# A recommendation tower on one core: the row numbers for the one-hot lookups are spread by TensorE, and the compares write an accumulator

## The diff under test

The broadcast loads of the ids are gone. Two small loads bring the ids of all hot tables, VectorE turns them into floats once, and for each unit TensorE multiplies one column of an identity, broadcast, with them: that puts a table's 256 ids on all partitions of a PSUM bank, and ScalarE copies them to `ids_b`, now float. The bank is one of the two that the layers had; the layers of all but the last two chunks use a single bank. The plan puts lookups between the gram products and between the groups of the layers, where they stood in blocks. Each compare has a second operation that adds zero and an accumulator that writes a sum for each partition to `found`, which nothing reads.

```diff
-    BEHIND, WITH_TURNS, AHEAD_OF_MLP, IN_MLP = 10, 4, 8, 4
+    IN_GRAM, WITH_TURNS, AHEAD_OF_MLP, IN_MLP = UNIT_STEPS[0] + 1, 10, 7, 14
...
-            plan += spread(turns(2 * c)[:-1], late) + turns(2 * c)[-1:] + early[:4] + grams(2 * c) + early[4:]
...
-        plan += behind + spread(turns(2 * c + 1), with_turns)
+            plan += spread(turns(2 * c)[:-1], late) + turns(2 * c)[-1:] + spread(grams(2 * c), in_gram)
+        plan += spread(turns(2 * c + 1), with_turns)
         if c:
-            plan += before_mlp[:4] + [("split_high", c - 1)] + before_mlp[4:6] + [("split_low", c - 1)] + before_mlp[6:]
-            plan += mlp(c - 1, 1) + in_mlp[:2] + mlp(c - 1, 2) + in_mlp[2:] + mlp(c - 1, 3)
+            plan += before_mlp[:1] + [("split_high", c - 1)] + before_mlp[1:4] + [("split_low", c - 1)] + before_mlp[4:]
+            for n, group in enumerate(mlp_groups(c - 1)):
+                plan += group + in_mlp[2 * n:2 * n + 2]
...
-        plan += ahead + grams(2 * c + 1) + [("dense_split", c)]
+        plan += spread(grams(2 * c + 1), ahead) + [("dense_split", c)]
...
+            def show_ids(c, u):
+                unit = units_to(c, u)
...
+                if unit:
+                    pe.wait_ge(ids_out, unit)
+                for j, t in enumerate(UNITS[u]):
+                    of, at = (alone_f, c) if t == IDS_ALONE else (ids_f, (t - IDS_FIRST) * CHUNKS + c)
+                    r = of.shape[0]
+                    last = nc.tensor.matmul(ps_ids[:, j, :], pick[0:r, at:at + 1].to_broadcast([r, P]), of[:],
+                                            start=True, stop=True)
+                last.then_inc(ids_shown, 1)
...
+            def take_ids(c, u):
+                unit, many = units_to(c, u), len(UNITS[u])
+                act.wait_ge(ids_shown, unit + 1)
+                if unit >= IDS_BUFS:
+                    act.wait_ge(hot_ready, unit_end(*unit_list[unit - IDS_BUFS]))
+                copy(ids_b[0:VP, unit % IDS_BUFS, 0:many, :], ps_ids[0:VP, 0:many, :]).then_inc(ids_out, 1)
...
                 nc.vector.tensor_scalar(onehot[0:VP, n % OH_BUFS, 0:many, :], ids_b[0:VP, unit % IDS_BUFS, 0:many, :],
-                                        row_no[UNIT_STEPS[u]][0:VP, s:s + 1], None, ALU.is_equal).then_inc(hot_ready, 1)
+                                        row_no[UNIT_STEPS[u]][0:VP, s:s + 1], 0.0, ALU.is_equal, ALU.add,
+                                        accum_out=found[0:VP, n % OH_BUFS:n % OH_BUFS + 1]).then_inc(hot_ready, 1)
```

More of the change, by code:

```diff
@@ L30 @@
 LATE_STEPS = 5
+IDS_AHEAD = 4
+IDS_FIRST, IDS_LAST, IDS_ALONE = 3, 18, 20
 def group_features(group):
@@ L149, in mlp, with mlp_groups @@
         return [("mlp", c, 3, 0, k) for k in range(M2)]
+    def mlp_groups(c):
+        return ([[("mlp", c, 1, m, k) for k in slices] for m in range(M1)]
+                + [[("mlp", c, 2, m, k) for k in range(M1)] for m in range(M2)] + [mlp(c, 3)])
     MLP_GROUPS = M1 + M2 + 1
-    EARLY = UNIT_STEPS[0]
-    BEHIND, WITH_TURNS, AHEAD_OF_MLP, IN_MLP = 10, 4, 8, 4
+    IN_GRAM, WITH_TURNS, AHEAD_OF_MLP, IN_MLP = UNIT_STEPS[0] + 1, 10, 7, 14
     plan = []
@@ L159, in build @@
         late, ahead = hot_items(c, -LATE_STEPS) if c else [], hot_items(c + 1, 0, -LATE_STEPS)
-        early, ahead = ahead[:EARLY + 1], ahead[EARLY + 1:]
+        in_gram, ahead = ahead[:IN_GRAM], ahead[IN_GRAM:]
+        with_turns, ahead = ahead[:WITH_TURNS], ahead[WITH_TURNS:]
+        before_mlp, ahead = ahead[:AHEAD_OF_MLP], ahead[AHEAD_OF_MLP:]
+        in_mlp, ahead = ahead[:IN_MLP], ahead[IN_MLP:]
         if c == 0:
@@ L164, in build @@
             plan += first[:6] + spread(turns(0), first[6:])
-            plan += grams(0) + [("low", 7)] + early + [("low", 8)]
+            plan += grams(0) + [("low", 7)] + in_gram + [("low", 8)]
         else:
-            plan += spread(turns(2 * c)[:-1], late) + turns(2 * c)[-1:] + early[:4] + grams(2 * c) + early[4:]
[L168 to L171, removed]
-        plan += behind + spread(turns(2 * c + 1), with_turns)
+            plan += spread(turns(2 * c)[:-1], late) + turns(2 * c)[-1:] + spread(grams(2 * c), in_gram)
+        plan += spread(turns(2 * c + 1), with_turns)
         if c:
-            plan += before_mlp[:4] + [("split_high", c - 1)] + before_mlp[4:6] + [("split_low", c - 1)] + before_mlp[6:]
-            plan += mlp(c - 1, 1) + in_mlp[:2] + mlp(c - 1, 2) + in_mlp[2:] + mlp(c - 1, 3)
+            plan += before_mlp[:1] + [("split_high", c - 1)] + before_mlp[1:4] + [("split_low", c - 1)] + before_mlp[4:]
+            for n, group in enumerate(mlp_groups(c - 1)):
+                plan += group + in_mlp[2 * n:2 * n + 2]
         else:
             plan += [("w1", k) for k in slices] + before_mlp + in_mlp
-        plan += ahead + grams(2 * c + 1) + [("dense_split", c)]
+        plan += spread(grams(2 * c + 1), ahead) + [("dense_split", c)]
     c = CHUNKS - 1
@@ L186, in build @@
     plan += [("mlp", c, 1, m, k) for k in slices for m in range(M1)] + mlp(c, 2) + mlp(c, 3)
+    shown_at = {}
+    for c, u in unit_list:
+        n = hot_number[c, u, 0]
+        shown_at[hot_steps[max(n - HOT_AHEAD - IDS_AHEAD, 0)]] = ("ids", c, u)
+    plan = [each for item in plan for each in
+            ([shown_at[item[1:]]] if item[0] == "hot" and item[1:] in shown_at else []) + [item]]
     def slice_rows(k):
@@ L216, in build @@
         onehot = sb("onehot", [P, OH_BUFS, 2, CHUNK], F32R)
-        ids_b = sb("ids_b", [P, IDS_BUFS, 2, CHUNK], I32)
+        ids_f = sb("ids_f", [P, CHUNK], F32R)
+        alone_f = sb("alone_f", [CHUNKS, CHUNK], F32R)
+        found = sb("found", [P, OH_BUFS], F32)
+        ids_b = sb("ids_b", [P, IDS_BUFS, 2, CHUNK], F32)
+        pick = sb("pick", [P, P], F32R)
         sizes = sorted(set(UNIT_STEPS))
@@ L223, in build @@
         pairs = sb("pairs", [P, KP, CHUNK], F32)
+        ids_i, alone_i = pairs[:, 0, :].bitcast(I32), pairs[0:CHUNKS, 1, :].bitcast(I32)
         x_hi = sb("x_hi", [P, KP + 1, CHUNK], F32R)
@@ L252, in build @@
         ps_gram = [psum(f"ps_gram{n}", [P, 512]) for n in range(2)]
-        ps_mlp = [psum(f"ps_mlp{n}", [P, 512]) for n in range(2)]
+        ps_mlp = psum("ps_mlp", [P, 512])
+        ps_ids = psum("ps_ids", [P, 2, CHUNK])
         const_ready = sem("const_ready")
@@ L259, in build @@
         gathers = [[sem(f"gathers{n}_{q}") for q in range(len(FIRST_GROUPS))] for n in range(2)]
-        ids_up = [sem(f"ids_up{n}") for n in range(IDS_BUFS)]
+        ids_up = [sem(f"ids_up{n}") for n in range(2)]
+        ids_out = sem("ids_out")
+        ids_ready = sem("ids_ready")
+        ids_shown = sem("ids_shown")
         table_up = [sem(f"table_up{t}") for t in hot]
@@ L329, in mlp_bank @@
                 return ps_turn[m % 2][:].rearrange("p f b -> p (f b)")[:, 0:CHUNK]
[L330 to L339, removed]
+            if c >= CHUNKS - 2 and (MLP_GROUPS * c + group_index(layer, m)) % 2:
+                return ps_ids[:, 0, :]
+            return ps_mlp[:, 0:CHUNK]
         per_slice = len(lines) // KP
@@ L483, in turn_group @@
                 last.then_inc(turn_ready, 1)
+            def show_ids(c, u):
+                unit = units_to(c, u)
+                if unit < 2:
+                    pe.wait_ge(ids_ready, 2 + unit)
+                if unit:
[6 more added lines that the diff above has]
+                last.then_inc(ids_shown, 1)
             def hot_step(c, u, s):
@@ L524, in mlp_product @@
                 ps = mlp_bank(c, layer, m)
-                if k == (KD if layer == 1 else 0) and n >= 2:
-                    if not (last_chunk and layer == 1):
+                if k == (KD if layer == 1 else 0) and n >= 1:
+                    if last_chunk and layer == 1:
+                        if m < 2:
+                            pe.wait_ge(mlp_out, MLP_GROUPS * c)
+                        else:
+                            pe.wait_ge(turn_out, turns_to(NT) - turns_by_dve(NT))
+                    elif n <= MLP_GROUPS * (CHUNKS - 2):
+                        pe.wait_ge(mlp_out, n)
+                    else:
                         pe.wait_ge(mlp_out, n - 1)
[L528 to L531, removed]
                 if layer == 1:
@@ L559, in _ @@
                     turn_group(*what)
+                elif kind == "ids":
+                    show_ids(*what)
                 elif kind == "hot":
@@ L600, in take_lookups @@
                 last.then_inc(look_out, 1)
-                if unit + IDS_BUFS < len(unit_list):
-                    load_ids(nc.scalar, unit + IDS_BUFS)
             def take_gram(t, kb):
@@ L657, in take_mlp @@
                 last.then_inc(mlp_out, 1)
-            for n in range(IDS_BUFS):
-                load_ids(nc.scalar, n)
+            nc.scalar.dma_start(alone_i, ids_t[IDS_ALONE:IDS_ALONE + 1, :].rearrange(
+                "o (c b) -> (o c) b", c=CHUNKS)).then_inc(ids_up[0], 16)
+            nc.scalar.dma_start(ids_i, ids_t[IDS_FIRST:IDS_LAST + 1, :].rearrange(
```

(11 more changed lines are left out.)

## The computation

```python
# B = 2048 rows, 26 tables of 1,000 to 125,000 rows, D = 128, F = 27 features
e = jnp.stack([tbl_0[ids[:, 0]], ..., tbl_25[ids[:, 25]]], axis=1)
combined = jnp.concatenate([dense[:, None, :], e], axis=1)          # (B, 27, 128)
interactions = jnp.einsum('bfd,bgd->bfg', combined, combined)
flat = interactions[:, iu, ju]                                      # 351 pairs, upper triangle
h = jnp.concatenate([dense, flat, dense], axis=1)                   # (B, 607)
h = jnp.maximum(h @ W_top1 + b_top1, 0.0)                           # 607 -> 512
h = jnp.maximum(h @ W_top2 + b_top2, 0.0)                           # 512 -> 256
y = h @ W_top3                                                      # 256 -> 1
```

## Where the time went without the edit

| | before |
|---|---|
| time, median of 3 runs | 413.35 us (411.07 to 414.69) |
| profiled execution: its time, and its span | 412.26 us, 410.4 us |
| TensorE (PE) busy | 347.7 us, 85% |
| GpSimd (POOL) busy | 282.7 us, 69% |
| VectorE (DVE) busy | 217.0 us, 53% |
| ScalarE (ACT) busy | 158.3 us, 39% |
| chain that ended last, by engine | PE 56%, POOL 24%, issue 10%, DMA 4% |
| wait of TensorE's lookups for a compare | 24.5 us in 7 waits, longest 11.6 us |
| wait of GpSimd's gathers for TensorE's turns | 2.4 us in 8 waits |
| TensorE busy from 60 to 340 us of the span | 255.6 of 280 us |
| time from one lookup matmul's start to the next, full clock | 0.12 us |

### One profiled run, no edit

How to read it: one execution, slowest core, us unless ns; L and a number is a source line. 1 busy time by engine, 2 the same in 40 slices (tenths; PEclk the granted TensorE clock), 3 DMA queues, 4 the chain that set the end, 5 groups by cost and what they waited for, 6 DMA issues and landing times.

```text
span 410.4 us, 9788 instructions
## 1 busy us (share of the span) xinstructions
PE 347.7 (85%) x4060; PEld 323.5 (79%) x4060; DVE 217.0 (53%) x446; ACT 158.3 (39%) x282; POOL 282.7 (69%) x284
## 2 busy tenths in 40 slices
PE   0197796987899799979999699999999879957877
PEld 0197696977889699879989699799989778956765
DVE  0397686776527573567437473477447651631110
ACT  2246343433335252443425252354335322552323
POOL 5787777777777777777777777777777777770000
PEclk9998986998999899998999699999999989995889
DMA  4997495456314752476334562356244721241300
GB/s 108 261 258 154 122 209 143 89 135 143 80 47 120 134 130 65 76 139 138 86 63 113 139 126 58 74 136 155 71 77 111 165 75 53 88 103 38 66 7 0
DMA packets 52867, 44.66 MB, mean 109 GB/s; under 512 B 33420, under 2 KB 44948, under 8 KB 52824
## 3 DMA queue, kind: packets, MB, share of 16 engines
q0 software_dynamic: 8832, 18.11, 16.7%
q1 hardware_dynamic: 34408, 16.76, 16.6%
q10 hardware_dynamic: 9584, 9.18, 12.8%
HBM read 38.04 MB, written 5.98 MB: 107 GB/s over the span
## 4 chain that ended last, share of the span: by engine, by line
PE 56%; POOL 24%; issue 10%; DMA 4%; ACT 3%; DVE 2%; POOLq 0%; ACTq 0%; DVEq 0%
POOL rows L459 24%; PE ps_hot L496 22%; PE ps_gram L516 11%; PE ps_mlp L541 10%; PE ps_mlp L547 6%; PE ps_turn L482 5%; DMA rows<-in_tbl,idx 3%; PE ps_mlp L551 2%; DVE x_lo L733 1%; ACT x_hi L570 1%; DMA idx<-in_ids 1%; PE ps_turn L541 1%; ACT x L570 1%; POOLq L201 0%; ACT y L570 0%
## 5 line engine op out<-in xcount | busy, mean ns | idle before, releaser
L459 POOL DMA_INDIRECT rows<-in_tbl,idx x276 | 281.8, 1021 | 86.8 <-issue 81.4
L706 DVE TENSOR_SCALAR onehot<-ids_b,row_no 125x512 fp32r<-125x512 int32 (+1 forms) x326 | 143.6, 484 | 85.7 <-PE ps_hot L496 84.8
L496 PE MATMUL ps_hot<-onehot,tab_hi 125*128 125x256 f32 x588 | 167.9, 316 | 24.5 <-DVE onehot L706 24.5
L496 PE MATMUL ps_hot<-onehot,tab_lo 125*128 125x256 f32 x588 | 156.7, 297 | 0.0
L496 PEld LDWEIGHTS ps_hot<-onehot,tab_hi 125*128 125x128 f32 x588 | 121.5, 207 | 30.4 <-issue 14.5
L496 PEld LDWEIGHTS ps_hot<-onehot,tab_lo 125*128 125x128 f32 x588 | 121.8, 207 | 0.2
L516 PE MATMUL ps_gram<-x 128*54 128x54 f32 x2048 | 62.5, 221 | 13.8 <-issue 9.4
L516 PEld LDWEIGHTS ps_gram<-x 128*54 128x54 f32 x2048 | 58.4, 137 | 18.6 <-issue 11.3
L346 DVE COPY cells<-ps_gram 54x432 f32<-54x432 f32 x64 | 39.0, 611 | 52.4 <-PE ps_gram L516 43.2
L482 PE MATMUL ps_turn<-ident,rows 128*128 128x128 f32 x292 | 47.5, 286 | 16.3 <-DMA rows<-in_tbl,idx 13.3
L570 ACT ACTIVATE x<-ps_hot 128x256 f32<-128x256 f32 (+2 forms) x54 | 33.6, 673 | 60.8 <-PE ps_hot L496 57.5
(11 more groups left out here) (40 smaller groups left out, 126.2 us busy)
## 6 DMA issues: line engine op xcount, KB each, us to landing
ids_b<-in_ids_t ACTq DMA_DIRECT2D x31, 256.0 KB
gram_scratch<-cells SPq DMA_DIRECT2D x64, 91.1 KB
rows<-in_tbl,idx POOLq DMA_INDIRECT x276, 2.5
pairs<-gram_scratch SPq DMA_DIRECT2D x96, 26.0 KB
x<-in_tbl SPq DMA_DIRECT2D x3, 448.0 KB
ids_b<-in_ids_t ACTq DMA_DIRECT2D x8, 128.0 KB
rows<-in_r_dense_output SPq DMA_DIRECT2D x16, 64.0 KB
w<-in_tbl SPq DMA_DIRECT2D x2, 448.0 KB
```

Of the source, the lines that this page charges most:

```text
L459: pool.indirect_dma_start(rows[:, t % 2, row_slot[f], :], None, tables[f - 1], bass.IndirectOffsetOnAxis(ap=idx[:, t, f - 1:f], axis=0)).t ...
L496: last = nc.tensor.matmul(ps_hot[unit % 2][:, j, :], tab[0:VP, s, :], onehot[0:VP, n % OH_BUFS, j, :], start=(s == 0 and part == 0 and j = ...
L706: nc.vector.tensor_scalar(onehot[0:VP, n % OH_BUFS, 0:many, :], ids_b[0:VP, unit % IDS_BUFS, 0:many, :], row_no[UNIT_STEPS[u]][0:VP, s:s + ...
```

## Expected

GpSimd's gathers were taken to pace the kernel; they would end 20 us earlier, with TensorE taking part back, so 413 less 14 gives about 399 us, range 389 to 410 us, chance 0.79 of faster by over 1%.

## On the chip

New time over old: 0.9715, so faster.

The changed kernel takes 400.45 us (400.1 to 401.14) against 413.04 us: a ratio of 0.9715, 95% interval 0.9673 to 0.9758. It was forecast at 399 us.

The account below looks back on a forecast made before the run.

Parts of the forecast that it names:

- The compare falls to one element at a time: VectorE: writing the accumulator makes compares about 0.69 us and 0.43 us, some 65 us more work, off the path.
- the 0.9 us a compare that would have made the kernel slower: VectorE: accumulator's own write makes compares 0.9 us, lookups wait in every chunk, about 419 us; chance of slower 0.10.
- Gathers would end 20 us earlier, and 14 us would reach the end: GpSimd: gathers end near 350 us, 20 us earlier; TensorE takes part back, so 14 us count.
- wholly undisturbed: GpSimd: slower compares leave gathers undisturbed, at 0.94 us plus 0.30 us issue; compares and the like had cost about 20 us.
- the tail stayed: End of kernel: some 40 us of products and layers after the last gather stay.
- The slower compares need the new order: Plan: lookups between products and layers give VectorE time for slower compares; 35 steps of 0.69 us a chunk leave little slack.
- The removed broadcasts were off the path: Id loads: the removed broadcasts were off the path, and ScalarE, 39% busy, carries the copies; no gain counted.
- Showing the ids costs TensorE about 8 us: TensorE: 70 matmuls that show ids add about 8 us at 0.12 us each.

## Review

### Why the prediction was right

**The main cause.** The kernel before was paced by GpSimd's gathers, and VectorE's fast compares made these gathers longer. The accumulator ends that: the mean gather falls from 1.021 to 0.970 us, and the last one starts at 353.4 in place of 369.3 us. With the accumulator alone put into the old kernel the mean gather is 0.966 us. With the accumulator taken out of the changed kernel, the gathers are back at 1.023 us and the kernel takes 408.05 us, ratio 0.9944 to the kernel before where the whole change has 0.9715. That GpSimd set the pace is shown apart from the change: the old kernel with 14 of its 276 gathers left out took 398.35 us.

**The compare falls to one element at a time: right.** It was put at 0.69 us for 512 elements, 65 us more VectorE work in all. The trace has a start every 0.667 us where VectorE is never held, and VectorE's busy time went from 217.0 to 282.0 us; the 0.9 us a compare that would have made the kernel slower did not come. That a slow compare is enough was not claimed, and is not so: a two-input compare of 696 ns, without an accumulator, kept the mean gather at 1.013 us and the kernel at 406.09 us. The runs fit an access to SBUF that both engines share, used by the old compare and by two-input operations and not by the compare with an accumulator; no row names it, so this reason is argued and not shown. The Trainium skill, "GPSIMD Engine Reference", section "8. Key points", says that GpSimd shares its SBUF interfaces with VectorE and that VectorE instructions contend in a 2-port performance mode or with two SBUF inputs. For two inputs the trace agrees: in the changed kernel every gather over 1.1 us after the first 60 us, six of them, starts within 0.7 us of the start of a two-input split. No row shows which mode the old compare was in.

**Gathers would end 20 us earlier, and 14 us would reach the end: nearly right, in part by luck.** They end 15.9 us earlier, and the medians differ by 12.6 us (the profiled spans by 11.1). Shorter gathers give 14.1 of the 15.9 us, and a first gather that starts 1.9 us earlier, which the forecast did not have, gives the rest. The gathers were not left wholly undisturbed: over an undisturbed 0.945 us each they still lose 6.9 of the 21.0 us, 4.6 us of it in the first 60 us, where each of the eight gathers over 1.1 us overlaps a two-input operation of VectorE. After the last gather's start 45.9 us remain where 41.1 did: TensorE has become the pacer in the middle, with 45.25 us a chunk, while 34 undisturbed gathers at 1.25 us take 42.5 us. What follows the seventh split of the layers' inputs takes 29.5 us in both kernels, so the tail stayed, as forecast.

**The slower compares need the new order: right in kind, and larger than it was said.** It was one clause of the forecast; in the runs it decides the sign. The accumulator put alone into the old kernel gave a ratio of 1.0107, because TensorE then waited 23 times for a compare. The changed kernel with the old order gave 1.0362, part of which may be the single bank of the layers: TensorE waited 13.6 us for ScalarE there. The runs do not separate the two.

**The removed broadcasts were off the path: wrong.** They cost the start. With the ids broadcast again in the changed kernel, the first split of the layers' inputs starts at 108.59 in place of 102.50 us. The traces show what came earlier: on ScalarE the first halves of the second and third tables were made at 15.4 and 18.8 us before and at 8.8 and 11.3 us after, both behind the landing of their table, and GpSimd's first gather starts at 4.6 and 2.7 us. ScalarE's timeline, two lines of the kernel before and two of the changed one:

```profile
15.38 1.06 ACT L570 ACTIVATE tab_hi<-w 125x1024 fp32r<-125x1024 f32 x1 [5.52 <-DMA w<-in_tbl]
18.80 1.06 ACT L570 ACTIVATE tab_hi<-x 125x1024 fp32r<-125x1024 f32 x1 [2.37 <-DMA x<-in_tbl]
...
8.77 1.06 ACT L610 ACTIVATE tab_hi<-w 125x1024 fp32r<-125x1024 f32 x1 [1.34 <-DMA w<-in_tbl]
11.29 1.06 ACT L610 ACTIVATE tab_hi<-x 125x1024 fp32r<-125x1024 f32 x1 [1.47 <-DMA x<-in_tbl]
```

With the broadcasts put back into the changed kernel, these two come at 14.6 and 17.7 us again, and the first gather at 4.6 us. This gain needs the accumulator too: with the small loads and the old compares the first split is at 107.94 us.

**Showing the ids costs TensorE about 8 us: right in size.** The chunks are 45.25 us apart with it and 44.45 us without, 0.8 us each for the five intervals; over the last four of them, where TensorE waits only 4.4 us in all in either, it is 45.24 against 44.26 us, 0.98 us each. This and the gain at the start that the forecast missed nearly cancel: with the ids by broadcast the profiled span is 399.1 us, against 399.3 us (the ratios, 0.9812 and 0.9715, would leave the change up to 1% ahead). So the sum came out well with terms off in opposite ways: shorter gathers gave 14.1 us and not 20, and the start gave what had been put at nothing.

**The clock is not the main cause.** TensorE's granted clock rose from 0.938 to 0.982 of full speed over the span, but the old kernel with fewer gathers ran at 0.957 and took 398.35 us, and the changed one with the old order at 0.976 and took 425.12 us. Near the same clock the causes remain: at 0.954 to 0.961 the old kernel took 409.71 and 410.63 us on a chip where the one with fewer gathers took 396.73 to 399.12 us; and the changed kernel without the accumulator took 405.84 us in its execution at 0.979, where the changed one took 400.10 to 401.14 us at 0.982 to 0.983. That is some 5 of the 7.6 us between the medians of these two; whether the rest is the clock's own or comes of the same waits is open. The stretch between the sixth and the seventh split, in which 3.7 us are won, holds some of it: before, 10.2 us of that stretch, from 368.4 us on, ran at half of full speed, beginning in the first of two waits of TensorE for the last rows (2.6 and 2.2 us), and in the changed kernel none of it did.

### What to carry to other kernels

When GpSimd's gathers pace a kernel, look at the longest and the median of them, and at what VectorE does beside the long ones: an operation that is slower by itself but leaves the gathers alone can be the cheaper one, if VectorE has time to spare and the consumer's order leaves room for it. Such an exchange is two changes that need each other; here each of the two without the other half lost most of the gain or more. To find the pacer, leave a few instances of its work out of the old kernel: one run says what a cheaper one is worth.

### What the runs showed of the hardware that was not expected

Two-input compares in an unbroken row lengthen only the first gathers beside them. GpSimd's and VectorE's timelines in the changed kernel with a two-input compare in place of the one with an accumulator:

```profile
186.80 1.34 POOL L479 DMA_INDIRECT rows<-in_tbl,idx  x1 [0.30 <-issue]
188.45 0.95 POOL L479 DMA_INDIRECT rows<-in_tbl,idx  x1 [0.30 <-issue]
...
194.71 0.94 POOL L479 DMA_INDIRECT rows<-in_tbl,idx  x1 [0.30 <-issue]
195.95 1.17 POOL L479 DMA_INDIRECT rows<-in_tbl,idx  x1 [0.30 <-issue]
...
186.03 9.40 DVE L756 TENSOR_TENSOR onehot<-ids_b,row_no 125x512 fp32r<-125x512 f32 x15
195.35 0.95 DVE L785 TENSOR_TENSOR x_lo<-pairs,x_hi 117x768 fp32r<-117x768 f32 x1
```

The first gather that starts in the row takes 1.34 us, the next six 0.94 or 0.95 us, and the one that meets the next split 1.17 us. In this run's unbroken rows of four or more compares, 39 gathers come third or later beside the row and end within it, and none of them takes over 0.95 us. In the kernel before, whose one-input compares had no accumulator, all seven such gathers took over 1.1 us. Fifteen compares in 9.40 us are about 1.25 us a pair, the same as one gather with its issue, so the gathers may have fallen into step with the gaps between compares. That is not tested; it may be why the mean gather, 1.013 us, stayed under the 1.03 to 1.15 us that were expected for this run. The compares with the accumulator start every 0.667 us, 1.33 us a pair, which cannot stay in step with 1.25 us, and there the gathers stay short all the same.
